# A graph network on 50000 nodes: a dense pass cut into quarter ticks and shared out over four stages

**Trace summary.** The page is one execution under the profiler, slowest core; times in us unless marked ns, Lnnn a source line. Parts: engine busy times, 40 slices in busy tenths (PEclk is TensorE's granted clock), DMA queues, the critical chain, the costliest instruction groups (busy, mean ns, idle before and its releaser), DMA issues. The chain is left out here.

```text
span 2808.4 us, 45894 instructions
## 1 busy us (share of the span) xinstructions
PE 2219.7 (79%) x12035; PEld 1761.8 (63%) x12222; DVE 2035.9 (72%) x6660; ACT 1411.8 (50%) x3395; POOL 1525.1 (54%) x1610
## 2 busy tenths in 40 slices
PE   3888888888888888878999999544459999994443
PEld 3777777777777777766878888311137777771111
DVE  7777777777777777768888999544446666668886
ACT  4566566566566556645666666322223333333443
POOL 6565655665566566536666666122234444434776
PEclk9999999999999999988999999755569999995555
DMA  4444444444444444434555555455555555544664
GB/s 157 142 143 141 143 142 147 143 146 144 148 144 143 151 144 147 138 101 148 173 165 171 171 171 171 122 163 158 164 154 167 167 165 167 166 140 148 178 176 134
DMA packets 306226, 428.62 MB, mean 153 GB/s; under 512 B 50628, under 2 KB 207440, under 8 KB 305968
## 3 DMA queue, kind: packets, MB, share of 16 engines
q1 hardware_dynamic: 262768, 335.62, 37.7%
q0 software_dynamic: 43200, 90.05, 11.9%
HBM read 244.87 MB, written 182.53 MB: 152 GB/s over the span
## 5 line engine op out<-in xcount | busy, mean ns | idle before, releaser
L1173 PE MATMUL bank<-e_rhs,e_eq 128*128 128x260 f32 x400 | 241.2, 707 | 289.6 <-issue 198.4
L1133 PE MATMUL bank<-w_qs,e_inT 128*128 128x512 f32 (+1 forms) x1800 | 435.6, 383 | 9.0 <-DVE e_atT L862 6.6
L556 ACT ACTIVATE d_x<-d_x,d_rs 128x256 f32<-128x256 f32 x784 | 407.0, 598 | 51.8 <-DVE d_rs L734 51.8
L390 POOL TENSOR_TENSOR d_x<-d_x,b_all 128x1024 f32<-128x1024 f32 x98 | 234.6, 2394 | 329.1 <-DMA d_x<-in_x 328.0
L1061 PE MATMUL bank<-w_qs,d_hT 128*128 128x256 f32 x2352 | 387.7, 315 | 0.0
L1173 PEld LDWEIGHTS bank<-e_rhs,e_eq 128*128 128x128 f32 x400 | 100.2, 311 | 429.7 <-issue 270.3
L1133 PE MATMUL bank<-w_kv,e_inT 128*128 128x512 f32 x1200 | 347.6, 425 | 0.0
L1043 PE MATMUL bank<-d_x1T,w_qs 128*128 128x512 f32 x1176 | 345.5, 440 | 1.3 <-DVE d_x1T L776 1.3
L1061 PEld LDWEIGHTS bank<-w_qs,d_hT 128*128 128x128 f32 x2352 | 336.8, 208 | 1.1
L1133 PEld LDWEIGHTS bank<-w_qs,e_inT 128*128 128x128 f32 x1800 | 308.4, 192 | 40.3
L640 ACT ACTIVATE e_qsv<-bank 128x512 f32<-128x512 f32 x200 | 119.4, 597 | 392.3 <-PE bank L1133 392.3
(11 more groups left out here) (155 smaller groups left out, 5064.2 us busy)
## 6 DMA issues: line engine op xcount, KB each, us to landing
self_val<-e_qsv SPq DMA_DIRECT2D x200, 256.0 KB, 2.7
c_in<-self_val SPq DMA_DIRECT2D x200, 256.0 KB, 2.8
d_x<-in_x SPq DMA_DIRECT2D x98, 512.0 KB, 5.6
out<-d_x SPq DMA_DIRECT2D x97, 512.0 KB, 3.2
e_row<-in_dst_rows SPq DMA_DIRECT2D x300, 64.0 KB, 3.6
e_attr<-in_attr SPq DMA_DIRECT2D x100, 128.0 KB
z_table<-e_sd SPq DMA_DIRECT2D x100, 128.0 KB, 5.5
z_table<-e_z SPq DMA_DIRECT2D x100, 128.0 KB, 3.5
```

The source lines that it names most:

```text
L390: nc.gpsimd.tensor_tensor(v, v, b0_all[:, None, :].to_broadcast([P, J, D]), ALU.add).then_inc(x_biased, 1)
L556: last = nc.scalar.activation(v, v, ACT.Identity, bias=d_rs[:, 1, which, j:j + 1], scale=d_rs[:, 0, which, j:j + 1])
L1133: last = nc.tensor.matmul(out_, cols(e_inT[:, t % 2, d, :], first + kk), w[:, p, kk, col:col + width], start=False, stop=(d, p, kk) == (HI ...
L1173: nc.tensor.matmul(TOT_BANK[t % EB][:, 0:CW], e_eq[:, t % EB, :], e_rhs[:, t % EB, :], start=True, stop=True).then_inc(c_tot, 1)
```

**Starting point.**

| what | value |
|---|---|
| time, median of 3 runs | 2811.14 us (2808.47 to 2813.16) |
| profiled execution, and its span | 2810.23 us, 2808.4 us |
| PE (matmul) busy | 2219.7 us, 79% |
| DVE busy | 2035.9 us, 72% |
| ACT busy | 1411.8 us, 50% |
| POOL busy | 1525.1 us, 54% |

**Reference program.**

```python
x = layernorm(x + L0(x, edge_attr_256))      # messages over edges, normed by degree, plus a bias
x = layernorm(x + L1(x, edge_attr_128))      # two transformer convolutions with a ReLU between
# one transformer convolution, H = 4 heads of C = 64:
k_j = (x @ Wk + bk)[src] + e; q_i = (x @ Wq + bq)[dst]; v_j = (x @ Wv + bv)[src] + e
alpha = softmax over the edges of a destination of (q_i * k_j).sum / sqrt(C)
out = segment_sum(v_j * alpha, dst) + x @ Ws + bs
```

**Patch.** The dense pass is cut into ticks of four quarters; `dense(k, q)` is the part of one engine in one quarter of tick k. Each part works on a group whose input another engine made a tick before (or, for a few, in the same quarter). The 424 quarters from -8 to 415 are shared out in order: 364 over 107 steps of the first edge pass, 8 over the row lookup, 10 over each of the two softmaxes, and 32 over 107 steps of the first combining pass. To leave the dense buffers and PSUM banks 0 to 4 untouched there, the mask and softmax scratch moves off the dense rows, the softmax and combining sums move to banks 5 to 7 (three sums in flight, not four), the product q*k reads q from PSUM, and ScalarE copies only the other half of that bank. The lookup of the destination rows is no longer 100 gathers on GpSimd but scans on VectorE after the edge pass, with transposes on TensorE.

```diff
...
-M_DB = 2
+FIRST_QUARTER, LAST_QUARTER = -8, 4 * (GROUPS + 6)
+IN_ROWS, IN_SOFTMAX = 8, 10
+IN_COMBINE = 32
+FOR_EDGES = LAST_QUARTER - 2 * IN_SOFTMAX - IN_COMBINE - IN_ROWS
+FIRST_STEP, EDGE_STEPS = -3, TILES + 7
...
-        m_area = d_x.rearrange("p b n -> p (b n)")[0:TILES, 0:M_DB * GD]
-        m_same = m_area[:, 0:2 * P].rearrange("t (r s) -> t r s", r=2)
-        m_a, m_f, m_r = (m_area[:, (1 + i) * H * P:(2 + i) * H * P] for i in range(3))
+        m_same = sb("m_same", [TILES, 2, P])
+        m_area = e_sd.rearrange("p b r d -> p (b r d)")[0:TILES, :]
+        m_a, m_f, m_r = (m_area[:, i * H * P:(i + 1) * H * P] for i in range(3))
...
-        TOT_BANK = bank[0:4]
+        S_BANK = bank[5:8]
+        TOT_BANK, TB = bank[5:8], 3
...
+        def quarters(start, count, i, parts):
+            for n in range(start + count * i // parts, start + count * (i + 1) // parts):
+                yield n // 4, n % 4
...
+            def dense(k, q):
+                if q == 0:
+                    store_y(k - 6)
+                    if k + 2 >= 4:
+                        load_x(k + 2)
...
+            for i in range(EDGE_STEPS):
+                first_pass(FIRST_STEP + i)
+                for k, q in quarters(FIRST_QUARTER, FOR_EDGES - FIRST_QUARTER, i, EDGE_STEPS):
+                    dense(k, q)
+            at = FOR_EDGES
+            for k, q in quarters(at, IN_ROWS, 0, 1):
+                dense(k, q)
+            at += IN_ROWS
...
+                    gather(src_at[:, t:t + 1], node_map, src_idx[:, t:t + 1], MAP, map_read)
...
+            def dense(k, q):
+                if q == 0:
+                    bias(k + 1)
...
+            def dense(k, q):
+                if q == 0:
+                    deviations(k)
+                    normalise(0, k - 1, k)
+                elif q == 1:
+                    h_high(k - 3, 0)
+                elif q == 2:
+                    normalise(1, k - 5, k)
+                else:
+                    h_high(k - 3, 1)
+                    x1_high(k - 2)
...
-                        nc.scalar.activation(e_qsv[:, b, 0:2 * D], QS_BANK[t % 2][:, :], ACT.Copy).then_inc(qs_out, 1)
+                        nc.scalar.activation(e_sv[:, b, 0:D], QS_BANK[t % 2][:, D:2 * D], ACT.Copy).then_inc(qs_out, 1)
...
+            def dense(k, q):
+                if q == 0:
+                    factors(k)
+                    moments(0, k, k)
+                    y_rows(k - 4, 0)
+                elif q == 1:
+                    h_low(k - 3, 0)
+                elif q == 2:
+                    y_rows(k - 4, 1)
+                    moments(1, k - 4, k)
+                else:
+                    h_low(k - 3, 1)
+                    x1_low(k - 2)
...
-            dve.wait_ge(map_read, 16 * 2 * TILES)
-            nc.vector.tensor_tensor(src_at[:, :], src_at[:, :], own_row[:, :], ALU.max).then_inc(rows_known, 1)
-            nc.vector.tensor_tensor(dst_at[:, :], dst_at[:, :], own_row[:, :], ALU.max).then_inc(rows_known, 1)
...
+            fw, bw = slice(0, 32), slice(32, 64)
+            step = chain(dve, r_step, 0, R_STEPS)
+            step(nc.vector.tensor_copy(r_x, r_own))
+            step(nc.vector.tensor_tensor_scan(r_last[:, ::-1], m_same[:, 1, ::-1], r_x[:, ::-1], -BIG, ALU.min, ALU.max))
+            step(nc.vector.tensor_copy(m_end[:, 32:33], r_last[:, 0:1]))
+            at = FOR_EDGES
+            for k, q in quarters(at, IN_ROWS, 0, 3):
+                dense(k, q)
+            dve.wait_ge(r_ends, 1)
+            step(nc.vector.tensor_copy(m_rows[:, :], S_BANK[0][0:64, 0:TILES]))
+            step(nc.vector.memset(m_in[:, :], -BIG))
+            step(nc.vector.tensor_tensor_scan(m_scan[bw, ::-1], m_gate[bw, 0, ::-1], m_rows[bw, ::-1], -BIG, ALU.min, ALU.max))
+            nc.vector.tensor_tensor(m_in[bw, 0:TILES - 1], m_scan[bw, 1:TILES], m_gate[bw, 1, 0:TILES - 1], ALU.min).then_inc(r_step, 1)
+            for k, q in quarters(at, IN_ROWS, 1, 3):
+                dense(k, q)
+            dve.wait_ge(r_cin, 1)
+            nc.vector.tensor_copy(m_cin[:, :], S_BANK[1][0:TILES, 0:64]).then_inc(r_step, 1)
+            dve.wait_ge(r_step, 8)
+            nc.vector.tensor_tensor_scan(r_last[:, ::-1], m_same[:, 1, ::-1], r_x[:, ::-1], m_cin[:, 32:33],
+                                         ALU.min, ALU.max).then_inc(r_step, 1)
+            dve.wait_ge(map_read, 16 * TILES)
+            nc.vector.tensor_tensor(src_at[:, :], src_at[:, :], own_row[:, :], ALU.max).then_inc(rows_known, 1)
+            for k, q in quarters(at, IN_ROWS, 2, 3):
+                dense(k, q)
+            dve.wait_ge(r_rows, 1)
+            nc.vector.tensor_scalar(dst_at[:, :], S_BANK[2][:, 0:TILES], float(SLOTS), None, ALU.add).then_inc(rows_known, 1)
+            at += IN_ROWS
...
-                    nc.vector.tensor_tensor(e_prod[:, :], e_prod[:, :], e_qsv[:, b, 0:D], ALU.mult).then_inc(prod, 1)
+                    nc.vector.tensor_tensor(e_prod[:, :], QS_BANK[t % 2][:, 0:D], e_prod[:, :], ALU.mult).then_inc(prod, 1)
...
-                for t in range(-3, TILES + 2 * l):
+                for t in range(-3, TILES + 4):
                     out_rows(t)
+                    if l == 0:
+                        for k, q in quarters(at, IN_COMBINE, t + 3, TILES + 7):
+                            dense(k, q)
+                if l == 0:
+                    at += IN_COMBINE
...
+            def dense(k, q):
+                if q == 0:
+                    y_product(k - 4, 0)
+                elif q == 1:
+                    h_product(k - 3, 0)
+                elif q == 2:
+                    y_product(k - 4, 1)
+                else:
+                    h_product(k - 3, 1)
+                    x1_transposes(k - 2)
...
+            def first_pass(o):
                 g_transposes(o + 1)
-                y_product(o - 1, 0)
                 messages(o)
-                y_product(o - 1, 1)
                 g_sums(o - 1)
+            for i in range(EDGE_STEPS):
+                first_pass(FIRST_STEP + i)
+                for k, q in quarters(FIRST_QUARTER, FOR_EDGES - FIRST_QUARTER, i, EDGE_STEPS):
+                    dense(k, q)
+            at = FOR_EDGES
+            pe.wait_ge(g_lo, TILES)
+            pe.wait_ge(g_rhs, TILES)
+            pe.wait_ge(g_z, TILES)
+            pe.wait_ge(r_step, 3)
+            for k, q in quarters(at, IN_ROWS, 0, 3):
+                dense(k, q)
+            nc.tensor.transpose(S_BANK[0][:, 0:TILES], m_end[:, :], ident[0:TILES, 0:TILES]).then_inc(r_ends, 1)
+            for k, q in quarters(at, IN_ROWS, 1, 3):
+                dense(k, q)
+            pe.wait_ge(r_step, 7)
+            nc.tensor.matmul(S_BANK[1][0:TILES, 0:64], m_in[:, :], ident[0:64, 0:64], start=True, stop=True).then_inc(r_cin, 1)
+            for k, q in quarters(at, IN_ROWS, 2, 3):
+                dense(k, q)
+            pe.wait_ge(r_step, 9)
+            nc.tensor.transpose(S_BANK[2][:, 0:TILES], r_last, ident[0:TILES, 0:TILES]).then_inc(r_rows, 1)
+            at += IN_ROWS
...
-                    reused(pe, qs_out, u, 2)
+                    reused(pe, prod, u, 2)
...
+                for k, q in quarters(at, IN_SOFTMAX, 0, 3):
+                    dense(k, q)
...
+                for t in range(-3, TILES + 4):
+                    if 0 <= t < TILES:
+                        u = l * TILES + t
+                        pe.wait_ge(c_eq, u + 1)
+                        pe.wait_ge(c_carry, u + 1)
+                        if t >= TB:
+                            pe.wait_ge(c_z, u - TB + 1)
+                        nc.tensor.matmul(TOT_BANK[t % TB][:, 0:CW], e_eq[:, t % EB, :], e_rhs[:, t % EB, :],
+                                         start=True, stop=True).then_inc(c_tot, 1)
+                    if l == 0:
+                        for k, q in quarters(at, IN_COMBINE, t + 3, TILES + 7):
+                            dense(k, q)
...
```

More of the change, by code:

```diff
@@ L345, in _ @@
                         store_hs(t - 1)
+                for k, q in quarters(at, IN_SOFTMAX, 0, 1):
+                    dense(k, q)
+                at += IN_SOFTMAX
                 all_landed(sp, sv_out, (l + 1) * TILES)
@@ L419, in node_rows_step, with first_pass @@
                     scatter(node_map, N, dst_row[:, k:k + 1], last_idx[:, k:k + 1], map_written)
-                elif k < 3 * TILES:
+                elif k < 2 * TILES:
                     if k == TILES:
                         pool.wait_ge(map_written, 16 * TILES)
[L423 to L433, removed]
+                    t = k - TILES
+                    gather(src_at[:, t:t + 1], node_map, src_idx[:, t:t + 1], MAP, map_read)
+            def dense(k, q):
+                if q == 0:
+                    bias(k + 1)
+            def first_pass(o):
                 gather_src(o + 3)
@@ L438, in _ @@
                 if o >= 0:
-                    for k in range(3):
-                        node_rows_step(3 * o + k)
+                    for k in range(2):
```

(137 more changed lines are left out.)

116 lines of the change are left out of this document (73 added, 43 removed).

**Outcome.** Run time went up by 2.6%.

The changed kernel takes 2886.33 us, median of 4 runs (2865.69 to 2898.86), where the kernel before takes 2812.12, the median of its 4 runs (the table ahead of the prediction has the first three, 2811.14): a ratio of 1.0259, 95% interval 1.0198 to 1.032. The profiled execution is the fastest of the four, 2865.69 us with a span of 2863.9 us.

A forecast was written before the change was run, and what follows sets the result against it. TensorE was taken to bound the first edge pass; some 150 us gained there, less 20 to 30 us in the first combining pass and 20 to 30 in lookup and softmaxes, net about -100, gave 2710 us, range 2640 to 2775.

The forecast's parts named there:

- the first edge pass some 150 us shorter: First edge pass: 983 us of TensorE work plus 90 to 100 us idle, against 1230 us before, some 150 us gained.
- given back in other stages: First combining pass loses 20 to 30 us; lookup and softmaxes together another 20 to 30 us, leaving about -100 us net.
- I leave about half of the old idle time in, 90 to 100 us: First edge pass: idle time assumed to remain because VectorE's and ScalarE's parts follow TensorE's closely in the last quarter.
- the wait for the output bank: First edge pass: second half of the dense output product waits for VectorE, 101.7 us in 700; mostly removed by the change.
- The work term: First edge pass, TensorE: 91 dense ticks of 7.4 us plus 100 edge tiles of 3.1 us make 983 us.
- The idle term: First edge pass: about half of TensorE's old idle time stays, 90 to 100 us.
- The first combining pass with its 8 ticks of dense work: First combining pass: 59 us of added TensorE work mostly fits into waits, costing 20 to 30 us.
- softmaxes and lookup: Lookup as a chain of scans, and softmaxes with dense quarters between their steps, together cost 20 to 30 us.
- The other side that was named: First combining pass: half-clock quarters delay the carry about 130 us; first pass gains only 90; about 2890 us; slower: 0.07.

**Why the prediction was wrong.**

The prediction said 2710 us: the first edge pass some 150 us shorter, 40 to 60 us of that given back in other stages. The kernel became slower, 2886.33 against 2812.12 us.

*Main cause: the order of TensorE's list in the first edge pass.* TensorE has three parts in an edge step: it transposes the rows of a tile, makes the messages (products of the rows that the step before transposed) and sums them. Before, the halves of a dense output product stood between these parts; the change put the three into one row, with the dense quarters behind it. TensorE then reaches the messages before ScalarE has emptied their bank, which it does behind its own dense work, and while TensorE is held there and in the sums, ScalarE and VectorE run out of dense products (ScalarE waited 193.0 us in 700 for those of the hidden rows, and 94.1 with the three parts spread out). With nothing changed but the messages and the sums done one dense quarter later the kernel took 2712.02 us, and with the sums put behind the dense quarters of the step as well 2696.85 us, 189 us less than the change and 4% less than the kernel before. The pass then ended 222 us earlier than in the kernel before, where 150 us had been expected: that gain had been lost to a new wait.

*The step that failed: "I leave about half of the old idle time in, 90 to 100 us".* The prediction had seen that the wait for the output bank would go, and it did: from 101.7 to 14.7 us in 700. It then took half of the old idle time for what stays, without asking, part by part, what each part would wait for at its new place. In 700 us the messages' wait went from none to 82.5 us, the sums' to 12.6 and that of the dense output products for VectorE's low part of their input to 25.9. TensorE's idle time went from 102 to 135 us in 700 (700 less 598.26 and less 564.67 busy), though it had fewer dense quarters to do. In 60 steps that is 2.26 us a step, some 226 us over the 100 tiles, where 90 to 100 had been put. A step fell only from 12.28 to 11.67 us, and the pass ended 57 us earlier, not 150. The work term was right: 3.1 us for the edge parts and 3.4 quarters of a tick of 7.4 us make 9.4 us a step, and TensorE was busy 9.41 (564.67 us in 60 steps). The idle term would have been right for another order: with the parts spread out TensorE idled 0.93 us a step (65 us in 70.3 steps), some 93 us over 100 tiles.

The Trainium skill, "Perfetto Trace Analysis", section "Optimization Strategy", says to look for the gaps on the engine that one optimises, to find the semaphore that each waits for, and to make that dependency start sooner or finish faster. The trace agrees that the gap names the cause (133.7 us of the messages behind ScalarE over the whole first pass); here the cure was to let the waiting instruction come one quarter later.

*A second loss that the prediction did not see: the carry in the second combining pass, 27 to 39 us.* The sum has no term for this pass. ScalarE does the carry of a tile one place earlier in its list, ahead of the deviation that VectorE's factors need, in the second pass too. VectorE's step on tile t, which makes the factors of tile t - 2, then waits for the weighed rows of tile t + 2, whose transfer waits for the end of tile t - 2; before, it waited for those of tile t + 1. The pass grew from 246.1 to 278.1 us. With that order undone in the change the pass took 251.2 us and the kernel 2847.66 us, and with that order alone put into the kernel before 2842.48 against 2809.76 us. The rival, that three sum banks in place of four hold the sums up, fell: with four the kernel took 2884.01 us.

*What was given back, by size.* The first combining pass with its 8 ticks of dense work became 21.2 us longer, as estimated (20 to 30 us). The first softmax became 26.9 us longer and the second 2.7, and the lookup with its dense quarters 28 (47.4 us from the last product of the pass to the first of the projection, not 19.7). Together softmaxes and lookup cost some 57 us, where 20 to 30 was estimated; no run took them apart. In the two profiled executions, then, the pass gave 57 us, and lookup and softmaxes 57, the first combining pass 21 and the second 32 were lost: with 2 us in the rest, the 55.5 us between their spans.

*The other side that was named came true in its number only, by luck.* It said 2890 us, by quarters at half clock that hold the carry up by 4 us each, 130 us in all. In the first combining pass the granted clock rose instead, from 0.50 to 0.70, and the pass lost 21 us.

What stays open: why executions of the change differ by 33 us. Three profiled executions with the same lists in the first pass began the first projection at 1247.1, 1255.5 and 1266.9 us; the difference is spread over the pass. And no run joins the two cures, the parts spread out and the carry put back.

**What to carry to other kernels.**

When work is moved between the parts of an in-order list, take each part at its new place and ask what it waits for and where that stands in the other engine's list; a wait removed at one place says nothing of the waits that the new order makes. An instruction that waits for another engine's copy belongs behind independent work of its own list: here one dense quarter ahead of it, some 2 us of work, was worth 174 us over the pass. And a loop that two stages share should not be reordered for one of them without reading the other's loop of dependences: one place in ScalarE's list cost 33 us in a stage that the change was not about.

**What the runs showed of the hardware.**

*The clock of a mostly waiting stage rose with more work in it.* Windows of the first combining pass, before and after:

```profile
1797.00:2076.00 279.00, 120.31 (x200) 49.78 (x200) 133.49 (x690) 67.29 (x197) 74.00 (x195) 0.50 0.57 159
```

```profile
1793.00:2094.00 301.00, 176.28 (x575) 120.89 (x576) 182.12 (x842) 111.45 (x287) 81.40 (x200) 0.70 0.57 163
```

Before, the granted clock was 0.50, the lower level of 1.2 GHz, throughout; with the dense quarters between the sums it was 0.70 on average, so part of the pass ran at 2.4 GHz, and the median of the two matmul records that a sum shows took 468 ns, not 706. TensorE had 56 us more of busy time in a stage that grew by 21.

*A VectorE product of two SBUF tensors took several times as long beside a GpSimd addition.* Timelines of the first projection; the kernel before, then the one after, in which the product reads q from PSUM:

```profile
1402.47 1.84 DVE L909 TENSOR_TENSOR e_prod<-e_prod,e_qsv 128x256 f32<-128x256 f32 x1
1402.72 1.30 POOL L470 TENSOR_TENSOR e_sd<-e_sd,b_all 128x512 f32<-128x512 f32 x1
```

```profile
1404.51 0.41 DVE L1023 TENSOR_TENSOR e_prod<-bank,e_prod 128x256 f32<-128x256 f32 x1
1405.09 1.29 POOL L520 TENSOR_TENSOR e_sd<-e_sd,b_all 128x512 f32<-128x512 f32 x1
```

Before, it took 1433 ns in the mean over the first projection. By the timeline 70 of the 100 products lie beside that addition on GpSimd, as the one shown does, and took 1.56 to 2.30 us; the other 30 took 0.41 to 0.42. After, with one input in PSUM, 13 of 100 lie beside it, and all took 0.41 to 0.42 us. The Trainium skill, "GPSIMD Engine Reference", section "Key points", says that GpSimd shares its SBUF interfaces with VectorE and contends with instructions that have two SBUF inputs. The trace agrees, by the numbers above. It brought no time: TensorE binds the first projection (499 us busy of 503), which took 503.3 us before and 502.2 after.
